# Attribute products of two edge blocks on the two halves of TensorE's rows, with three PSUM banks for the sums

## The chip, the cores and the metric

The kernel runs on one core of a Trainium2 chip. The metric is the device time of one execution in microseconds. Before the change three executions took 2860.16, 2861.39 and 2861.85 us; the median is 2861.39 us.

## The reference

A graph network of two layers over 3125 nodes with 256 features and 53125 edges with 64 attributes each. The part around the change is the message passing of the first layer, with h the layer-normed node features:

```
edge_in = concatenate([h[row], h[col], edge_attr])      # 256 + 256 + 64
msg     = relu(edge_in @ W1.T + b1) @ W2.T + b2
agg     = segment_sum(msg, row)
h_new   = GRU(agg, h)
```

After it come a mixture of experts over the nodes, a graph attention layer and a small mixture of multilayer perceptrons. The kernel multiplies h by the first two parts of W1 once per node ahead of the edges (a table for each end), so that per edge only the attribute part is left to multiply, and it applies W2 after the sum over edges, folded into the GRU's weights.

## The kernel before, in words

The edges are sorted into blocks of 128 (B) so that all edges of a block belong to one tile of 125 nodes (T); there are 440 blocks (EB). The message phase (L516 to L650) works on one block after the other. The number of the node tile that a block belongs to is read at run time from a row of numbers (m.src_tile).

For a block the five engines do this:
- SyncE (L541) loads the records of two blocks at once: the attributes into attr, 128 edges by 2 blocks by 64, and the two last words (local node number, index of the other end) into tail.
- GpSimd (L556) gathers the other end's row of 256 numbers from the table in memory into got, one indirect DMA per block (L561).
- VectorE (L572) marks the one-hot matrix of edges against the 125 nodes (L579), adds the gathered rows to the sums in PSUM (add, L587), and adds the segment sums to the accumulator (take, L595).
- ScalarE narrows the one-hot matrix to bf16 (L605), copies the two transposes out of PSUM (L612 and L613) and applies relu (L618).
- TensorE transposes the attributes of two blocks in one go (L631, even blocks only), so that attrT holds block h=0's attributes on rows 0 to 63 and block h=1's on rows 64 to 127, and the one-hot matrix of each block (L633). sum_up (L635) then forms the sum before the relu in PSUM: the attribute product (L639), and three bf16 products (L641) that pick this end's row by the one-hot matrix, the float32 table being kept as three bf16 parts. segment (L645) multiplies the one-hot matrix by the messages (L649).

The weights of the attribute product lie in m.w1c, 128 rows by 2 by 256: for h=0 on rows 0 to 63 with zeros below, for h=1 on rows 64 to 127 with zeros above. So L639 multiplies all 128 rows of attrT each time, and the zeros drop the other block:

```
nc.tensor.matmul(p_pre[b % 2][:, 0:D], attrT[b // 2 % 2][:, :], w[:, b % 2, :], start=True, stop=False)
```

An f32 matmul of the program comes out as two weight loads and two matmuls in the profile.

Each engine runs its own order. The helper pipelined (L41) lays out the stages of an engine with a lag in blocks: at step s TensorE does segment of block s-7, sum_up of block s-4 and turn of block s-2; VectorE does take of s-8, add of s-5, mark of s; ScalarE relu of s-6, copy of s-3, narrow of s-1. It unrolls U blocks into one body, runs the body in a hardware loop, and writes out the first two bodies and the rest by hand. Stages that need a node tile's number have the numbers of a body read into registers at its start. Buffers that go by the block within a body (got, oh, attr, tail) come U or U/2 times, so U is also how far loads and gathers can run ahead. PSUM has eight banks, all used: two for p_t (transposed attributes), two for p_oh, two for p_pre (sums), two for p_seg.

Engines wait for each other by counting semaphores (marked, thinned, turned, copied, pre, added, relued, summed, taken). sum_up of block q waits until block q is copied and until q-1 blocks are added, which frees its bank of p_pre.

The phase after it (gru_phase, L668) uses TensorE with matmuls of 128 rows (L709) and, once per output part, with a matmul of only 2 rows (L710), in turn, per node tile.

Of the kernel before, what the change touches and what calls it, by code (L numbers as in the profile page):

```python
# [9 lines left out]
ALU = mybir.AluOpType  # L10
# [4 lines left out]
N, D = 3125, 256  # L15
E = 53125
EA = 64
T = 125
NT = N // T
B = 128  # L20
# [4 lines left out]
REC = EA + 2  # L25

EB = (E + (B - 1) * NT) // B
U = 20
EB += -EB % 8

PB = (E + (2 * B - 1) * NT) // (2 * B)
# [8 lines left out]

def pipelined(eng, n, stages, U=2, row=None):  # L41

# [3 lines left out]
    most = max(st[0] for st in stages)  # L46
    first, end = (most + 2 * U - 1) // U, n // U
    if end - first < 2:
# [3 lines left out]
    back += -back % 4  # L52
    ahead = U - min((lag for lag, _ in looking), default=0)

# [32 lines left out]
def after(eng, sem, count):  # L87

    if not isinstance(count, int) or count > 0:
        eng.wait_ge(sem, count)  # L90


class Pool_:


    last = None
# [419 lines left out]
def message_phase(nc, m, recs, b_table, shared=None):  # L516

    with phase(nc, shared) as a:
        w = m.w1c
        attr = [a.sb(f"m_attr{b}", [B, 2, EA]) for b in range(U // 2)]  # L520
        tail = [a.sb(f"m_tail{b}", [B, 2, 2]) for b in range(U // 2)]
        got = [a.sb(f"m_got{b}", [B, D]) for b in range(U)]
        oh = [a.sb(f"m_oh{b}", [B, T]) for b in range(U)]
        thin = [a.sb(f"m_thin{b}", [B, T], BF16) for b in range(4)]
        attrT = [a.sb(f"m_attrT{b}", [2 * EA, B]) for b in range(2)]
        ohT = [a.sb(f"m_ohT{b}", [T, B], BF16) for b in range(4)]
        msg = [a.sb(f"m_msg{b}", [B, D + 1]) for b in range(4)]
        p_t = [a.ps(f"m_pt{b}", [B, 512]) for b in range(2)]
        p_oh = [a.ps(f"m_poh{b}", [T, 1024], BF16) for b in range(2)]
        p_pre = [a.ps(f"m_pre{b}", [B, 512]) for b in range(2)]  # L530
        p_seg = [a.ps(f"m_seg{b}", [T, 512]) for b in range(2)]
        rec_in = [a.sem(f"m_rec_in{b}") for b in range(U // 2)]
        got_in = m.indirect_sems(U)
        thinned, zeroed = a.sem("m_thinned"), a.sem("m_zeroed")
        marked, turned, copied, pre, added, relued, summed, taken, cleared = (
            a.sem("m_" + s) for s in ("marked", "turned", "copied", "pre", "added", "relued", "summed", "taken", "cleared"))
        block = a.block()

        @block.sync
        def _(sp):  # L540
            def load(k, b):  # L541
                q = U * k + 2 * b
                for h in range(2):
                    after(sp, got_in[2 * b + h], 16 * k)
                    sp.sem_inc(m.tick, 1)
                after(sp, turned, q + 1 - U + 1)
                sp.sem_inc(m.tick, 1)
                two = recs[bass.ds(q * B, 2 * B), :].rearrange("(h p) c -> p h c", h=2)
                with nc.allow_non_contiguous_dma(reason="two words of each record"):
                    sp.dma_start(tail[b][:, :, :], two[:, :, EA:REC]).then_inc(rec_in[b], 16)  # L550
                sp.dma_start(attr[b][:, :, :], two[:, :, 0:EA]).then_inc(rec_in[b], 16)
            pipelined(sp, EB // 2, [(0, load)], U // 2)

        @block.gpsimd
        def _(pool):
            def gather(k, b):  # L556
                q = U * k + b
                pool.wait_ge(rec_in[b // 2], 32 * (k + 1))
                after(pool, added, q - U + 1)
                pool.sem_inc(m.tick, 1)  # L560
                nc.gpsimd.indirect_dma_start(  # L561
                    out=got[b][:, :], out_offset=None, in_=b_table,
                    in_offset=bass.IndirectOffsetOnAxis(ap=tail[b // 2][:, b % 2, 1:2].bitcast(U32), axis=0)
                ).then_inc(got_in[b], 16)
            pipelined(pool, EB, [(0, gather)], U)

        @block.vector
        def _(dve):
            for b in range(4):
                nc.vector.memset(msg[b][:, D:D + 1], 1.0).then_inc(cleared, 1)  # L570

            def mark(k, b):  # L572
                q = U * k + b
                dve.wait_ge(rec_in[b // 2], 32 * (k + 1))
                after(dve, summed, q - U + 1)
                if isinstance(k, int) and q < 5:
                    nc.vector.memset(m.acc[:, 5 * q:5 * q + 5, 0:D + 1], 0.0).then_inc(zeroed, 1)
                    nc.vector.memset(m.acc[:, 5 * q:5 * q + 5, D + 1:D + 2], 1.0)
                nc.vector.tensor_scalar(oh[b][:, :], m.ramp[:, 0:T], tail[b // 2][:, b % 2, 0:1], None,  # L579
                                        ALU.is_equal).then_inc(marked, 1)  # L580

            def add(k, b):
                q = U * k + b
                dve.wait_ge(pre, q + 1)
                dve.wait_ge(got_in[b], 16 * (k + 1))
                after(dve, summed, q - 3)
                nc.vector.tensor_tensor(msg[b % 4][:, 0:D], p_pre[b % 2][:, 0:D], got[b][:, :], ALU.add).then_inc(added, 1)  # L587

            def take(k, b, t):
                q = U * k + b  # L590
                dve.wait_ge(summed, q + 1)
                dve.wait_ge(zeroed, 5)
                after(dve, taken, q)
                sums = tile_of(m.acc, t)[:, 0:D + 1]
                nc.vector.tensor_tensor(sums, sums, p_seg[b % 2][:, 0:D + 1],  # L595
                                        ALU.add).then_inc(taken, 1)
            pipelined(dve, EB, [(8, take, NT - 1), (5, add), (0, mark)], U, m.src_tile)

        @block.scalar
        def _(act):  # L600
            def narrow(k, b):
                q = U * k + b
                act.wait_ge(marked, q + 1)
                after(act, turned, q - 3)
                nc.scalar.copy(thin[b % 4][:, :], oh[b][:, :]).then_inc(thinned, 1)  # L605

            def copy(k, b):
                q = U * k + b
                act.wait_ge(turned, q + 1)
                after(act, pre, q - 2 if b % 2 == 0 else q - 3)  # L610
                if b % 2 == 0:
                    nc.scalar.copy(attrT[b // 2 % 2][:, :], p_t[b // 2 % 2][:, 0:B])  # L612
                nc.scalar.copy(ohT[b % 4][:, :], p_oh[b % 2][:, 0:B]).then_inc(copied, 1)  # L613

            def relu(k, b):
                q = U * k + b
                act.wait_ge(added, q + 1)
                nc.scalar.activation(msg[b % 4][:, 0:D], msg[b % 4][:, 0:D], ACT.Relu).then_inc(relued, 1)  # L618
            pipelined(act, EB, [(6, relu), (3, copy), (1, narrow)], U)

        @block.tensor
        def _(pe):
            pe.wait_ge(cleared, 4)

            def turn(k, b):
                q = U * k + b
                pe.wait_ge(thinned, q + 1)
                after(pe, copied, q - 1)
                if b % 2 == 0:
                    pe.wait_ge(rec_in[b // 2], 32 * (k + 1))  # L630
                    nc.tensor.transpose(p_t[b // 2 % 2][:, 0:B], attr[b // 2][:, :, :].rearrange("p h a -> p (h a)"),  # L631
                                        m.ident[:, :])
                nc.tensor.transpose(p_oh[b % 2][:, 0:B], thin[b % 4][:, :], m.ident_b[:, :]).then_inc(turned, 1)  # L633

            def sum_up(k, b, t):  # L635
                q = U * k + b
                pe.wait_ge(copied, q + 1)
                after(pe, added, q - 1)
                nc.tensor.matmul(p_pre[b % 2][:, 0:D], attrT[b // 2 % 2][:, :], w[:, b % 2, :], start=True, stop=False)  # L639
                for i in range(3):  # L640
                    last = nc.tensor.matmul(p_pre[b % 2][:, 0:D], ohT[b % 4][:, :],  # L641
                                            tile_of(m.a, t)[:, i * D:(i + 1) * D], start=False, stop=(i == 2))
                last.then_inc(pre, 1)

            def segment(k, b):  # L645
                q = U * k + b
                pe.wait_ge(relued, q + 1)
                after(pe, taken, q - 1)
                nc.tensor.matmul(p_seg[b % 2][:, 0:D + 1], oh[b][:, :], msg[b % 4][:, :], start=True, stop=True).then_inc(summed, 1)  # L649
            pipelined(pe, EB, [(7, segment), (4, sum_up, NT - 1), (2, turn)], U, m.src_tile)  # L650
# [1633 lines left out]
```

## Time and profile before

| what | value |
|---|---|
| median of three executions | 2861.39 us |
| the profiled execution | 2861.97 us |
| its span, first to last instruction | 2860.1 us |
| TensorE's mean granted clock (1 is 2.4 GHz) | 0.846 |
| TensorE busy with matmuls, share of the span | 75% |
| VectorE, ScalarE, GpSimd busy | 59%, 37%, 65% |
| attribute product L639, matmuls | 880, busy 263.5 us |
| segment product L649, matmuls | 880, busy 285.8 us |
| bf16 products L641, matmuls | 1320, busy 217.8 us |

In the profile PE stands for TensorE's matmuls, PEld for its weight loads (which can lie beside matmuls), DVE for VectorE, ACT for ScalarE, POOL for GpSimd, SP for SyncE. A row in order of time gives the start and the length in microseconds, then engine, line, operation and what is written from what. A length of matmuls includes their latency, so the distance from one start to the next is what tells how long one holds the array. "issue" is time in which an engine waited for nothing that the profile shows.

### The profile page before, as it was taken

What the parts mean: (1) busy time and instruction counts of PE and PEld (TensorE: products, weight loads), DVE (VectorE), ACT (ScalarE), POOL (GpSimd) and SP (SyncE); (2) the same over time, 40 slices, a digit from 0 to 9 for tenths busy, and PEclk for the clock granted to TensorE, in tenths of its full rate; (3) what the DMA queues carried; (4) which work ended last, traced back from release to release, by engine and by line L of the source; (5) the groups of instructions that cost most, each with busy time, mean ns of one, the idle gap of its engine ahead of it and who ended that gap; (6) DMA issues with size and microseconds to landing.
All of it is one profiled execution on the core that took longest, in us unless ns stands there. A gap on an engine that the chain in (4) does not pass through costs nothing. (4 is left out here: it accounts for less than half of the span.)

```text
span 2860.1 us, 53359 instructions
## 1 busy us (share of the span) xinstructions
PE 2146.7 (75%) x10465; PEld 1587.0 (55%) x10466; DVE 1687.2 (59%) x5601; ACT 1060.4 (37%) x3564; POOL 1870.3 (65%) x1990
## 2 busy tenths in 40 slices
PE   1007698559999999999475999996567666666787
PEld 0002233248888888844474999994355555555455
DVE  8817870047777777757421222224488888887556
ACT  0002011036666666622201333334444545444532
POOL 3767777767766666567457777775577777776320
PEclk9559555579999999999557999997698988888899
DMA  7343344435544444524622111113444444447000
GB/s 258 69 99 95 80 92 95 84 89 130 126 119 117 118 119 116 90 71 153 251 63 63 38 36 36 37 37 90 98 106 106 106 106 104 105 107 124 4 15 31
DMA packets 404079, 270.47 MB, mean 95 GB/s; under 512 B 313359, under 2 KB 352337, under 8 KB 402930
## 3 DMA queue, kind: packets, MB, share of 16 engines
q0 software_dynamic: 82816, 146.48, 20.3%
q1 hardware_dynamic: 310046, 106.05, 15.6%
q10 hardware_dynamic: 11092, 16.66, 2.0%
q14 instruction: 93, 0.76, 0.1%
q8 instruction: 32, 0.52, 0.1%
HBM read 198.17 MB, written 70.14 MB: 94 GB/s over the span
## 5 line engine op out<-in xcount | busy, mean ns | idle before, releaser
L1149 POOL DMA_INDIRECT sb_a_got<-scratch_table,sb_a_rec x464 | 449.4, 968 | 160.5 <-issue 120.0
L561 POOL DMA_INDIRECT sb_m_got<-scratch_b_table,sb_m_tail x440 | 416.5, 947 | 194.6 <-issue 115.0
L1702 POOL DMA_INDIRECT scratch_recs<-sb_rec,sb_ss_pos x384 | 369.1, 961 | 132.2 <-issue 120.3
L1268 PE MATMUL ps_a_po<-sb_a_got,sb_a_probT 128*125 128x258 f32 x928 | 291.8, 442 | 178.4 <-issue 116.4
L380 POOL DMA_INDIRECT scratch_recs<-sb_sd_rec,sb_sd_pos x288 | 287.6, 998 | 100.8 <-issue 86.1
L1268 PEld LDWEIGHTS ps_a_po<-sb_a_got,sb_a_probT 128*125 128x125 f32 x928 | 177.9, 213 | 230.8 <-issue 159.5
L649 PE MATMUL ps_m_seg<-sb_m_msg,sb_m_oh 128*125 128x257 f32 x880 | 285.8, 407 | 11.2 <-issue 10.9
L639 PE MATMUL ps_m_pre<-sb_w1c,sb_m_attrT 128*128 128x256 f32 x880 | 263.5, 381 | 0.4 <-ACT sb_m_ohT L613 0.4
L587 DVE TENSOR_TENSOR sb_m_msg<-ps_m_pre,sb_m_got 128x256 f32<-128x256 f32 x440 | 186.6, 424 | 98.6 <-PE ps_m_pre L641 93.9
L595 DVE TENSOR_TENSOR sb_acc<-sb_acc,ps_m_seg 125x257 f32 x440 | 186.3, 423 | 57.8 <-issue 33.2
L1080 ACT ACTIVATE sb_e_hid<-ps_e_ph,sb_b1s 128x128 f32<-128x128 f32 x448 | 121.6, 382 | 265.5 <-PE ps_e_ph L1051 260.7
L1233 ACT ACTIVATE sb_a_score<-sb_a_score,sb_a_top 125x256 f32<-125x256 f32 x232 | 117.8, 508 | 275.2 <-DVE sb_peak L1202 217.9
L641 PE MATMUL ps_m_pre<-sb_a,sb_m_ohT 125*128 x1320 | 217.8, 273 | 0.0
L1051 PEld LDWEIGHTS ps_e_ph<-sb_e_tokT,sb_e_wg 128*128 128x128 f32 x1792 | 212.3, 195 | 8.3 <-ACT sb_e_tokT L1073 5.5
L1051 PE MATMUL ps_e_ph<-sb_e_tokT,sb_e_wg 128*128 128x128 f32 x1792 | 212.8, 278 | 4.9 <-ACT sb_e_tokT L1073 3.7
L1102 DVE TENSOR_TENSOR sb_e_ans<-ps_e_py,sb_e_b 128x256 f32<-128x256 f32 x56 | 23.8, 425 | 311.0 <-PE ps_e_py L1061 311.0
L1061 PE MATMUL ps_e_py<-sb_w2s,sb_e_hid 128*128 x896 | 202.5, 379 | 0.0
L618 ACT ACTIVATE sb_m_msg<-sb_m_msg 128x256 f32<-128x256 f32 x440 | 185.4, 421 | 25.8 <-DVE sb_m_msg L587 25.1
L639 PEld LDWEIGHTS ps_m_pre<-sb_w1c,sb_m_attrT 128*128 128x128 f32 x880 | 167.7, 191 | 25.1 <-ACT sb_m_ohT L613 0.6
L1061 PEld LDWEIGHTS ps_e_py<-sb_w2s,sb_e_hid 128*128 128x128 f32 x896 | 166.0, 190 | 20.3
L641 PEld LDWEIGHTS ps_m_pre<-sb_a,sb_m_ohT 125*128 125x128 bf16 x1320 | 129.2, 98 | 70.3 <-issue 0.8
L1171 DVE TENSOR_SCALAR sb_a_mark<-sb_a_mark,sb_a_got 128x125 f32<-128x125 f32 x464 | 121.8, 322 | 64.2 <-DMA sb_a_got<-scratch_table,sb_a_rec 63.6
(347 smaller groups left out, 4499.8 us busy)
## 6 DMA issues: line engine op xcount, KB each, us to landing
scratch_recs<-sb_fs_blank SPq DMA_DIRECT2D x22, 660.0 KB, 10.1
sb_m_attr<-scratch_recs SPq DMA_DIRECT2D x220, 64.0 KB
sb_rec<-in_edge_attr SPq DMA_DIRECT2D x26, 512.0 KB
scratch_gates<-sb_hg_row ACTq DMA_DIRECT2D x25, 375.0 KB
sb_g_gate<-scratch_gates SPq DMA_DIRECT2D x25, 375.0 KB
sb_w1s<-in_L_ffn_W SPq DMA_DIRECT2D x8, 1024.0 KB
sb_w2s<-in_L_ffn_W SPq DMA_DIRECT2D x8, 1024.0 KB
sb_a_got<-scratch_table,sb_a_rec POOLq DMA_INDIRECT x464
```

Source lines behind the costliest of these rows:

```text
L380: nc.gpsimd.indirect_dma_start(out=recs, out_offset=bass.IndirectOffsetOnAxis(ap=pos[b][:, g:g + 1].bitcast(U32), axis=0), in_=rec[b][:, g ...
L561: nc.gpsimd.indirect_dma_start(out=got[b][:, :], out_offset=None, in_=b_table, in_offset=bass.IndirectOffsetOnAxis(ap=tail[b // 2][:, b % ...
L587: nc.vector.tensor_tensor(msg[b % 4][:, 0:D], p_pre[b % 2][:, 0:D], got[b][:, :], ALU.add).then_inc(added, 1)
L595: nc.vector.tensor_tensor(sums, sums, p_seg[b % 2][:, 0:D + 1], ALU.add).then_inc(taken, 1)
L639: nc.tensor.matmul(p_pre[b % 2][:, 0:D], attrT[b // 2 % 2][:, :], w[:, b % 2, :], start=True, stop=False)
L641: last = nc.tensor.matmul(p_pre[b % 2][:, 0:D], ohT[b % 4][:, :], tile_of(m.a, t)[:, i * D:(i + 1) * D], start=False, stop=(i == 2))
L649: nc.tensor.matmul(p_seg[b % 2][:, 0:D + 1], oh[b][:, :], msg[b % 4][:, :], start=True, stop=True).then_inc(summed, 1)
L1051: last = nc.tensor.matmul(p_h[b][j // 4][:, (j % 4) * B:(j % 4 + 1) * B], wg[b][:, i, j * B:(j + 1) * B], tokT[b][:, i, :], start=(i == 0) ...
L1061: last = nc.tensor.matmul(p_y[b][:, 0:D], hid[b][:, j, :], tile_of(w2s, e * 8 + j), start=(j == 0), stop=(j == 7))
L1149: nc.gpsimd.indirect_dma_start(out=got[b][:, h, :], out_offset=None, in_=table, in_offset=bass.IndirectOffsetOnAxis(ap=rec[b][:, h, 1:2].b ...
L1268: last = nc.tensor.matmul(p_o[b % 2][:, 0:HC], probT[b % 4][:, h * T:(h + 1) * T], got[b][:, h, :], start=(h == 0), stop=(h == 1))
L1702: nc.gpsimd.indirect_dma_start(out=recs, out_offset=bass.IndirectOffsetOnAxis(ap=at.bitcast(U32), axis=0), in_=rec[b][:, g, :], in_offset= ...
```

## The change

The attribute products of an even block and of the odd block after it are both issued in the even block's sum_up. Each takes its own 64 rows of attrT and of the weights (rows 0 to 63 and rows 64 to 127), and goes to its own PSUM bank. p_pre has three banks instead of two, and p_t one instead of two. The odd block's sum_up issues only its three bf16 products, and the wait for added stands in the even block's alone. U goes from 20 to 24, a multiple of 3 and of 4, so the bank numbers repeat from body to body; with U grows the number of buffers of got, oh, attr and tail; the loop then runs 16 bodies of 24 blocks, and 8 blocks are written out behind it.

```
--- before.py
+++ after.py
@@ -25,7 +25,7 @@
 REC = EA + 2
 
 EB = (E + (B - 1) * NT) // B
-U = 20
+U = 24
 EB += -EB % 8
 
 PB = (E + (2 * B - 1) * NT) // (2 * B)
@@ -525,9 +525,9 @@
         attrT = [a.sb(f"m_attrT{b}", [2 * EA, B]) for b in range(2)]
         ohT = [a.sb(f"m_ohT{b}", [T, B], BF16) for b in range(4)]
         msg = [a.sb(f"m_msg{b}", [B, D + 1]) for b in range(4)]
-        p_t = [a.ps(f"m_pt{b}", [B, 512]) for b in range(2)]
+        p_t = a.ps("m_pt", [B, 512])
         p_oh = [a.ps(f"m_poh{b}", [T, 1024], BF16) for b in range(2)]
-        p_pre = [a.ps(f"m_pre{b}", [B, 512]) for b in range(2)]
+        p_pre = [a.ps(f"m_pre{b}", [B, 512]) for b in range(3)]
         p_seg = [a.ps(f"m_seg{b}", [T, 512]) for b in range(2)]
         rec_in = [a.sem(f"m_rec_in{b}") for b in range(U // 2)]
         got_in = m.indirect_sems(U)
@@ -584,7 +584,7 @@
                 dve.wait_ge(pre, q + 1)
                 dve.wait_ge(got_in[b], 16 * (k + 1))
                 after(dve, summed, q - 3)
-                nc.vector.tensor_tensor(msg[b % 4][:, 0:D], p_pre[b % 2][:, 0:D], got[b][:, :], ALU.add).then_inc(added, 1)
+                nc.vector.tensor_tensor(msg[b % 4][:, 0:D], p_pre[b % 3][:, 0:D], got[b][:, :], ALU.add).then_inc(added, 1)
 
             def take(k, b, t):
                 q = U * k + b
@@ -609,7 +609,7 @@
                 act.wait_ge(turned, q + 1)
                 after(act, pre, q - 2 if b % 2 == 0 else q - 3)
                 if b % 2 == 0:
-                    nc.scalar.copy(attrT[b // 2 % 2][:, :], p_t[b // 2 % 2][:, 0:B])
+                    nc.scalar.copy(attrT[b // 2 % 2][:, :], p_t[:, 0:B])
                 nc.scalar.copy(ohT[b % 4][:, :], p_oh[b % 2][:, 0:B]).then_inc(copied, 1)
 
             def relu(k, b):
@@ -628,17 +628,21 @@
                 after(pe, copied, q - 1)
                 if b % 2 == 0:
                     pe.wait_ge(rec_in[b // 2], 32 * (k + 1))
-                    nc.tensor.transpose(p_t[b // 2 % 2][:, 0:B], attr[b // 2][:, :, :].rearrange("p h a -> p (h a)"),
+                    nc.tensor.transpose(p_t[:, 0:B], attr[b // 2][:, :, :].rearrange("p h a -> p (h a)"),
                                         m.ident[:, :])
                 nc.tensor.transpose(p_oh[b % 2][:, 0:B], thin[b % 4][:, :], m.ident_b[:, :]).then_inc(turned, 1)
 
             def sum_up(k, b, t):
                 q = U * k + b
                 pe.wait_ge(copied, q + 1)
-                after(pe, added, q - 1)
-                nc.tensor.matmul(p_pre[b % 2][:, 0:D], attrT[b // 2 % 2][:, :], w[:, b % 2, :], start=True, stop=False)
+                if b % 2 == 0:
+                    after(pe, added, q - 1)
+                    for h in range(2):
+                        half = slice(h * EA, (h + 1) * EA)
+                        nc.tensor.matmul(p_pre[(b + h) % 3][:, 0:D], attrT[b // 2 % 2][half, :], w[half, h, :],
+                                         start=True, stop=False)
                 for i in range(3):
-                    last = nc.tensor.matmul(p_pre[b % 2][:, 0:D], ohT[b % 4][:, :],
+                    last = nc.tensor.matmul(p_pre[b % 3][:, 0:D], ohT[b % 4][:, :],
                                             tile_of(m.a, t)[:, i * D:(i + 1) * D], start=False, stop=(i == 2))
                 last.then_inc(pre, 1)
```

## Rows read from the trace of the kernel before

**Rows 1.** Busy time in stretches; beside each engine its time and its instructions.
```profile
core 0: us, PE busy (x) PEld busy (x) DVE busy (x) ACT busy (x) POOL busy (x), PEclk, DMA share, GB/s
700.00:800.00 100.00, 97.75 (x607) 80.88 (x606) 74.07 (x214) 63.44 (x251) 73.77 (x78) 1.00 0.51 127
1100.00:1200.00 100.00, 97.78 (x607) 80.87 (x606) 74.24 (x216) 63.68 (x252) 64.83 (x69) 1.00 0.57 112
```
**Rows 2.** Waits from 640 to 1180 us: total, times, longest.
```profile
POOL sb_m_got L561 <- issue: 105.2, 299, 0.8
ACT sb_m_attrT L612 <- PE ps_m_poh L633: 98.7, 168, 0.6
DVE sb_m_msg L587 <- PE ps_m_pre L641: 82.6, 332, 0.4
PEld ps_m_seg L649 <- issue: 13.9, 19, 0.8
PE ps_m_seg L649 <- issue: 10.4, 19, 0.6
```
**Rows 3.** TensorE's matmuls in order of time over two blocks: start us, us.
```profile
802.75 0.59 PE L639 MATMUL ps_m_pre<-sb_w1c,sb_m_attrT 128*128 128x256 f32 x2
803.18 0.49 PE L641 MATMUL ps_m_pre<-sb_a,sb_m_ohT 125*128 x3
803.51 0.27 PE L631 MATMUL ps_m_pt<-sb_ident,sb_m_attr 128*128 128x128 f32 x1
803.62 0.22 PE L633 MATMUL ps_m_poh<-sb_ident_b,sb_m_thin 128*125 128x128 bf16 x1
803.68 0.65 PE L649 MATMUL ps_m_seg<-sb_m_msg,sb_m_oh 128*125 128x257 f32 x2
804.16 0.59 PE L639 MATMUL ps_m_pre<-sb_w1c,sb_m_attrT 128*128 128x256 f32 x2
804.60 0.49 PE L641 MATMUL ps_m_pre<-sb_a,sb_m_ohT 125*128 x3
...
804.99 0.65 PE L649 MATMUL ps_m_seg<-sb_m_msg,sb_m_oh 128*125 128x257 f32 x2
805.47 0.59 PE L639 MATMUL ps_m_pre<-sb_w1c,sb_m_attrT 128*128 128x256 f32 x2
```
**Rows 4.** Weight loads of the attribute and bf16 products: shortest, median, longest ns.
```profile
L639 PEld LDWEIGHTS ps_m_pre<-sb_w1c,sb_m_attrT x880: 186/190/338, 606.2 to 1219.9; 128*128 128x128 f32 x176
L641 PEld LDWEIGHTS ps_m_pre<-sb_a,sb_m_ohT x1320: 95/98/151, 606.8 to 1220.5; 125*128 125x128 bf16 x189
```
**Rows 5.** TensorE in order of time in the next phase, at L710.
```profile
1293.61 0.59 PE L709 MATMUL ps_g_prz<-sb_fold,sb_g_sT 128*125 128x512 f32 x1
...
1294.13 0.18 PEld L710 LDWEIGHTS ps_g_prz<-sb_fold_rows,sb_g_cT 2*125 2x125 f32 x1 [0.76 <-issue]
...
1294.66 0.59 PE L710 MATMUL ps_g_prz<-sb_fold_rows,sb_g_cT 2*125 2x512 f32 x1
...
1295.18 0.18 PEld L709 LDWEIGHTS ps_g_pn<-sb_fold,sb_g_sT 128*125 128x125 f32 x1 [0.76 <-issue]
...
1295.50 0.38 PE L709 MATMUL ps_g_pn<-sb_fold,sb_g_sT 128*125 128x256 f32 x1
```
**Rows 6.** Waits of TensorE's weight loads from 1240 to 1350 us.
```profile
PEld ps_g_prz L710 <- issue: 17.6, 23, 0.9
PEld ps_g_pn L709 <- issue: 17.5, 23, 0.8
```
**Rows 7.** GpSimd's gathers and one add of VectorE in order of time.
```profile
803.37 0.94 POOL L561 DMA_INDIRECT sb_m_got<-scratch_b_table,sb_m_tail  x1 [0.95 <-DVE sb_m_msg L587]
...
803.90 0.42 DVE L587 TENSOR_TENSOR sb_m_msg<-ps_m_pre,sb_m_got 128x256 f32<-128x256 f32 x1 [0.42 <-PE ps_m_pre L641]
...
804.62 0.95 POOL L561 DMA_INDIRECT sb_m_got<-scratch_b_table,sb_m_tail  x1 [0.30 <-issue]
```
**Rows 8.** Busy time in a stretch of the next phase, columns as above.
```profile
1260.00:1280.00 20.00, 20.00 (x62) 8.66 (x60) 14.22 (x34) 5.79 (x16) 14.98 (x18) 1.00 0.28 81
```

More of the change, by code:

```diff
@@ L27 @@
 EB = (E + (B - 1) * NT) // B
-U = 20
+U = 24
 EB += -EB % 8
@@ L527, in message_phase @@
         msg = [a.sb(f"m_msg{b}", [B, D + 1]) for b in range(4)]
-        p_t = [a.ps(f"m_pt{b}", [B, 512]) for b in range(2)]
+        p_t = a.ps("m_pt", [B, 512])
         p_oh = [a.ps(f"m_poh{b}", [T, 1024], BF16) for b in range(2)]
-        p_pre = [a.ps(f"m_pre{b}", [B, 512]) for b in range(2)]
+        p_pre = [a.ps(f"m_pre{b}", [B, 512]) for b in range(3)]
         p_seg = [a.ps(f"m_seg{b}", [T, 512]) for b in range(2)]
@@ L586, in add @@
                 after(dve, summed, q - 3)
-                nc.vector.tensor_tensor(msg[b % 4][:, 0:D], p_pre[b % 2][:, 0:D], got[b][:, :], ALU.add).then_inc(added, 1)
+                nc.vector.tensor_tensor(msg[b % 4][:, 0:D], p_pre[b % 3][:, 0:D], got[b][:, :], ALU.add).then_inc(added, 1)
             def take(k, b, t):
@@ L611, in copy @@
                 if b % 2 == 0:
-                    nc.scalar.copy(attrT[b // 2 % 2][:, :], p_t[b // 2 % 2][:, 0:B])
+                    nc.scalar.copy(attrT[b // 2 % 2][:, :], p_t[:, 0:B])
                 nc.scalar.copy(ohT[b % 4][:, :], p_oh[b % 2][:, 0:B]).then_inc(copied, 1)
@@ L630, in turn @@
                     pe.wait_ge(rec_in[b // 2], 32 * (k + 1))
-                    nc.tensor.transpose(p_t[b // 2 % 2][:, 0:B], attr[b // 2][:, :, :].rearrange("p h a -> p (h a)"),
+                    nc.tensor.transpose(p_t[:, 0:B], attr[b // 2][:, :, :].rearrange("p h a -> p (h a)"),
                                         m.ident[:, :])
@@ L637, in sum_up @@
                 pe.wait_ge(copied, q + 1)
-                after(pe, added, q - 1)
-                nc.tensor.matmul(p_pre[b % 2][:, 0:D], attrT[b // 2 % 2][:, :], w[:, b % 2, :], start=True, stop=False)
+                if b % 2 == 0:
+                    after(pe, added, q - 1)
+                    for h in range(2):
+                        half = slice(h * EA, (h + 1) * EA)
+                        nc.tensor.matmul(p_pre[(b + h) % 3][:, 0:D], attrT[b // 2 % 2][half, :], w[half, h, :],
+                                         start=True, stop=False)
                 for i in range(3):
-                    last = nc.tensor.matmul(p_pre[b % 2][:, 0:D], ohT[b % 4][:, :],
+                    last = nc.tensor.matmul(p_pre[b % 3][:, 0:D], ohT[b % 4][:, :],
                                             tile_of(m.a, t)[:, i * D:(i + 1) * D], start=False, stop=(i == 2))
```

## The prediction

> **What bounds the kernel now.** Device times reach from 2860.16 to 2861.85 us, so a difference under 0.2% (5.7 us) can't be told from none. I read busy time by stage first. The stage that the diff touches runs its 440 blocks from about 606 to 1223 us of the span. In it TensorE is busy 98 us in each 100, against 74 to 75 on VectorE, 64 on ScalarE and 65 to 74 on GpSimd, at full clock [rows 1]. So the stage is as long as TensorE's own sequence. The waits of its steady part say the same: VectorE and ScalarE wait for the sums and the transposes, GpSimd for its issue, while TensorE's only entry is 10.4 us ahead of the segment matmul, in 19 pieces that fall where the loop turns [rows 2]. What TensorE saves or adds here moves everything behind it one for one, since the next phase's first transposes read the finished sums.
>
> Then TensorE in order of time, over two blocks [rows 3]. From 802.75 to 805.47 a pair takes 2.72 us. An attribute product (L639) of one block comes as two matmuls of 256 columns and takes 0.43 us to the start of L641 (802.75 to 803.18), so 0.216 each, 0.864 for the pair's four. The three bf16 products (L641) take 0.33, the transposes (L631, L633) 0.11 and 0.06, and the segment matmuls 0.48. Nothing is lost between any of them: while one matmul streams, the next one's weights load, which the loads' 0.19 us (f32) and 0.10 us (bf16) [rows 4] would otherwise show as holes.
>
> **The change, part by part.**
> 1. The attribute products. Each block now contracts 64 rows instead of 128 of which 64 were zeros. The count stays: per pair four weight loads and four matmuls of 256 columns. A matmul's stream time goes by its columns, not its rows: in the next phase a 2-row matmul of 512 columns takes as long as a 128-row one (0.43 us, below). So the gain can come only from block h=1 on the lower half of the array running beside block h=0 on the upper. The issue order is a1, a2 (upper), b1, b2 (lower). a2 must follow a1 on the same rows, b2 must follow b1; only b1 can lie beside a2. That makes three steps instead of four: minus 0.216 per pair.
>
> 2. Entering and leaving the half array. The trace of before has no 64-row matmul; the nearest rows are the 2-row matmuls (L710) of the next phase, between matmuls of 128 rows [rows 5]. The last 128-row matmul of 512 columns starts at 1293.61 and has streamed by 1294.04. The 2-row load begins only at 1294.13, after 0.09 us, and isn't hidden: the second 2-row matmul starts at 1294.66, so the first began to stream 0.43 earlier, at 1294.23. Entering cost 1294.23 - 1294.04 = 0.20 us. Back: streamed at 1295.09, load at 1295.18, second matmul at 1295.50, so the first at 1295.28: 0.19 us. The waits show that this repeats each time, up to 0.9 us idle on the load side [rows 6]. The change enters and leaves once per pair. Entering: 0.20, same type of weights. Leaving goes to L641, whose bf16 load takes half an f32 load: 0.09 of emptying plus an exposed load between 0.01 (0.10 less the 0.09 by which the bf16 load is shorter) and 0.10 (as f32). I take 0.03, near the lower end, since the load's own row is that much shorter. Leaving: 0.12. Together +0.32 per pair; bounds 0 (if 64 rows don't behave as 2 rows do) and 0.39.
> By the Trainium skill (TensorEngine Tiling (Array Packing), Key Properties) changing the tiling mode, not just the tile, drains the array. That speaks against a design that goes in and out once per pair, and the 0.09 us ahead of the two loads agrees with it; by that rule both borders stay in the sum, and where it doesn't hold for 64 rows the time is rival F's. The same page (Theoretical Speedup) gives up to two times for a contraction of at most 64; by that the pair's four matmuls would take two steps, which is rival E.
>
> 3. Waits and banks. The wait for the adds now stands once per pair, with the same count as the even block's before, so nothing new is waited for. VectorE's add of block q-2 ends at 804.32 while the products of q start at 805.47, some 1.1 us to spare [rows 3, 7]. One bank p_t in place of two: the transpose of q already waits until block q-2 is copied, and that copy comes ahead of it on ScalarE, so the one bank costs nothing. Odd and even blocks become uneven (some 0.87 and 1.95 us); VectorE (0.75 x 2.72 = 2.0 us per pair) and ScalarE (1.7) fit below either, as an average, and lags of several blocks cover the unevenness. If that cover went, the segment matmul would wait for relu or take: I see no row for it and price it at 0.
>
> 4. U = 24. The loop turns 16 times instead of 20; 40 (then 48) blocks stand ahead of it, and 8 blocks behind it. A turn costs TensorE the 13.9 us / 19 = 0.73 us that its weight loads wait there [rows 2]; four fewer are -2.9 us. Each turn now reads 28 numbers instead of 24; were all of the cost theirs, 16 x 0.73 x 28/24 = 13.6 against 20 x 0.73 = 14.6, -1.0 us. I take -2. More gather buffers give nothing while TensorE is the bound.
>
> **Sum.** Per pair: -0.216 + 0.32 = +0.10 us; times 220 pairs = +22.9, rounded with the loop's -2 to +20 us. The profiled execution took 2861.97 us with a span of 2860.1; the median is 2861.39. On the median: 2881 us. The case's own range comes from the exposed bf16 load: +17 to +36, so 2878 to 2898.
>
> **Rivals.**
> - F, faster: 64-row matmuls go in and out without emptying the array. Place: the two borders of each pair; price: 0.32 x 220 = 70 us less than forecast; it decides below 0.216 us for both borders together, where the sign turns. Then 220 x 0.216 = 47.5 us are gained, and with -2: 2812. For it: no 64-row row exists; 2 rows may be a special case. Against: [rows 5, 6]. GpSimd sets a floor right there: gathers not held up by others start 1.25 us apart (803.37 to 804.62) [rows 7], 2.50 per pair against 2.72 - 0.22 = 2.50.
> - E, faster: borders as forecast, but all four matmuls in two steps: -0.432 + 0.32 = -0.11 per pair, -25 - 2: 2835. Against: each product's two matmuls stand next to each other in the program, and a2 can't start before a1 has streamed.
> - B, slower still: b1's weights load only once a2 has begun, as every load in this trace begins with the start of the matmul ahead. Then b1 starts a load's 0.10 us (1294.13 to 1294.23) behind a2: +0.10 x 220 = 23 more, 2904. Both B and the forecast fit the rows; in the forecast the lower half is free, so its load needn't wait.
> - C, slower: no overlap at all, four steps and two borders: +0.32 x 220 = +70, -2: 2929.
> - D, the change doesn't do what it says: the products run as before on the whole array, no border, no overlap: -2: 2859, no difference.
> - The clock: TensorE would have to stay idle more. In the phase with the 2-row matmuls it stays at full clock (1.00) with the same borders [rows 8], so I give this nothing.
>
> **Chances.** Forecast 0.34: it needs the border cost seen twice in the trace and the overlap of one matmul in four. B 0.18, C 0.12: the same border, less overlap. D 0.10. E 0.10. F 0.16, since the border cost is carried over from 2 rows to 64. Slower by over 0.2%: 0.34 + 0.18 + 0.12 = 0.64; within: 0.10; faster: 0.26. The range takes in E (2835) below and C (2929) above, with a few us of slack, 2832 to 2932, and leaves F out. The slower cases alone (0.64) span 2878 to 2932.
>
> **What the profile after would show.** Right: a hole in TensorE's weight loads ahead of the upper product and ahead of the bf16 product that follows the lower one, once per pair each, under the waits for "issue"; from the last segment matmul's stream end to the first product's second matmul some 0.2 us more than 0.216; the lower product's first matmul starting within 0.02 us of the upper's second; pair 2.82 us; the body of 24 blocks at 12 x 2.82 + 0.75 = 34.6 us, and the phase about 20 us longer. B shows b1 0.10 us behind a2; C shows b1 0.216 behind a2 and a pair of 3.04; E shows a pair near 2.6; F shows no holes and a pair of 2.50, with GpSimd waiting no more for buffers but setting the pace; D shows 128 rows still. I'm wrong in the sign if the two borders together cost under 0.216 us, or if more than one matmul in four is hidden.

## The result and the profile after

Four executions of the changed kernel took 2828.61 to 2834.95 us, median 2831.68; the kernel before beside them 2861.62. The ratio is 0.9896, 95% interval 0.9879 to 0.9913: 30 us or 1.0% faster. The forecast was 2881 us, slower, with a range of 2832 to 2932: the sign was wrong, and the median lies 0.3 us below the range. The likeliest case failed; rival E (2835 us, chance 0.10) is what happened. The changed kernel measured once more beside the kernel before (run 9) came out 27 us faster.

The profiled execution took 2828.61 us with a span of 2826.8. First the stage, in stretches (columns as in [rows 1]):

```profile
core 0: us, PE busy (x) PEld busy (x) DVE busy (x) ACT busy (x) POOL busy (x), PEclk, DMA share, GB/s
700.00:800.00 100.00, 97.52 (x635) 64.31 (x634) 71.94 (x226) 66.19 (x263) 75.90 (x80) 1.00 0.53 130
1080.00:1180.00 100.00, 98.03 (x639) 64.94 (x640) 72.20 (x226) 65.70 (x261) 58.99 (x63) 1.00 0.53 104
```

The full clock and a TensorE busy 98 us in 100 have stayed, as in [rows 1]. The phase gets through more blocks: 226 instructions of VectorE in 100 us against 214. VectorE is still at 72, so TensorE is the bound as before. The waits of the stage (total, times, longest) answer to [rows 2]:

```profile
ACT sb_m_attrT L612 <- PE ps_m_poh L633: 138.0, 175, 0.8
DVE sb_m_msg L587 <- PE ps_m_pre L645: 97.2, 175, 0.7
PEld ps_m_pre L645 <- issue: 63.0, 190, 0.3
PEld ps_m_pre L642 <- ACT sb_m_ohT L613: 49.7, 148, 0.3
PEld ps_m_seg L653 <- issue: 15.7, 16, 1.0
PEld ps_m_pre L642 <- issue: 14.1, 42, 0.3
PE ps_m_seg L653 <- ACT sb_m_msg L618: 11.9, 15, 0.9
```

The first two lines are the other engines waiting for TensorE, as before. New are 63.0 us ahead of the loads of L645 in 190 waits, and 49.7 + 14.1 us ahead of the loads of L642 (the attribute product's new line) in 148 + 42 waits: 190 each, once per pair, 0.33 and 0.34 us. Most of the second group is put down to ScalarE's copy, but that copy isn't what held them: the load side is idle for the same 0.34 us where "issue" is named (below). These are the two borders. And the last cost of the loop's turn has grown from 13.9 us in 19 waits to 15.7 in 16. The last line is the same cost of the turn on the matmuls' side (10.4 us in 19 waits before). ScalarE's relu is named there, but not as its cause: at the turn near 822 us that relu ended at 822.50, and the matmul started at 823.17.

TensorE in order of time over a pair answers to [rows 3]:

```profile
802.02 0.70 PE L642 MATMUL ps_m_pre<-sb_w1c,sb_m_attrT 64*128 64x256 f32 x4
802.65 0.50 PE L645 MATMUL ps_m_pre<-sb_a,sb_m_ohT 125*128 x3
802.99 0.27 PE L631 MATMUL ps_m_pt<-sb_ident,sb_m_attr 128*128 128x128 f32 x1
803.10 0.22 PE L633 MATMUL ps_m_poh<-sb_ident_b,sb_m_thin 128*125 128x128 bf16 x1
803.16 0.65 PE L653 MATMUL ps_m_seg<-sb_m_msg,sb_m_oh 128*125 128x257 f32 x2
803.64 0.49 PE L645 MATMUL ps_m_pre<-sb_a,sb_m_ohT 125*128 x3
...
804.03 0.65 PE L653 MATMUL ps_m_seg<-sb_m_msg,sb_m_oh 128*125 128x257 f32 x2
804.61 0.70 PE L642 MATMUL ps_m_pre<-sb_w1c,sb_m_attrT 64*128 64x256 f32 x4
805.25 0.50 PE L645 MATMUL ps_m_pre<-sb_a,sb_m_ohT 125*128 x3
```

The pair goes from 802.02 to 804.61, 2.59 us instead of 2.72. The four matmuls of L642 hold 0.63 us (802.02 to 802.65), borders included, where the four of L639 took 2 x 0.43. The rest is unchanged: 0.34, 0.11, 0.06, 0.48.

The borders, from the loads and from the matmuls in a narrow window:

```profile
804.61 0.19 PEld L642 LDWEIGHTS ps_m_pre<-sb_w1c,sb_m_attrT 64*128 64x128 f32 x2 [0.34 <-issue]
...
805.24 0.11 PEld L645 LDWEIGHTS ps_m_pre<-sb_a,sb_m_ohT 125*128 125x128 bf16 x2 [0.33 <-issue]
```

```profile
804.61 0.49 PE L642 MATMUL ps_m_pre<-sb_w1c,sb_m_attrT 64*128 64x256 f32 x2
...
804.93 0.38 PE L642 MATMUL ps_m_pre<-sb_w1c,sb_m_attrT 64*128 64x256 f32 x2
805.25 0.28 PE L645 MATMUL ps_m_pre<-sb_a,sb_m_ohT 125*128 x1
```

The segment product's last matmul (second of the two from 804.03) starts at 804.30 and has streamed its 257 columns by 804.52; the loads of L642 start at 804.61 (0.09 after), both halves' at once (x2), and the second matmuls at 804.93, so the first ones began to stream 0.216 earlier, at 804.715: entering cost 0.20. They have streamed by 805.15, and L645's load starts at 805.24, again 0.09 after. Two matmuls ("x2") start at 804.61 and two at 804.93: **two steps of 0.216, not three**. What is left for leaving follows from the pair: 2.593 (median over the phase) - 2.720 + 4 x 0.216 - 2 x 0.216 = 0.305 for both borders, 0.20 and 0.105. The trace gives the second one directly too: L645's second matmul starts at 805.37, so its first, 0.11 long, began to stream at 805.26, 0.11 after 805.15.

Over the phase: 220 x (0.432 - 0.305) = 28 us gained. From the first to the last segment product it runs 584.0 us against 610.4, 26.4 less; the difference to 28 is the loop, below. The remaining 3 to 4 us of the 30 lie in stages whose code is the same (the phase starts 3 us earlier, which is from the stages ahead of it); they are of the size by which executions of one kernel differ. In run 9, the same kernel again, the phase starts 4 us later (first transpose at 606.1 instead of 602.0 us) and is as short (583.6 us), and the gain is 27 us.

One more thing shows in this trace: GpSimd's gathers often start only 1.25 to 1.27 us apart, held up by nothing but their own issue (for instance at 819.06, 820.31 and 821.58). That is some 2.5 us per pair against 2.593, so by this estimate only some 0.09 us per pair, 20 us in all, could still be gained on TensorE before GpSimd sets the pace.

### The profile page after: what moved, and what is told of

Same layout as the page of the kernel before. It is cut to its first block and busy times, and to the rows that moved or that the text cites. A ratio compares the mean times of both kernels' runs of the same rounds, so it can differ in the third digit from the quotient of the medians.

```text
span 2826.8 us, 52936 instructions
## 1 busy us (share of the span) xinstructions
PE 2107.9 (75%) x10465; PEld 1469.1 (52%) x10466; DVE 1648.6 (58%) x5601; ACT 1059.5 (37%) x3564; POOL 1871.5 (66%) x1990
## 5 line engine op out<-in xcount | busy, mean ns | idle before, releaser
L645 PE MATMUL ps_m_pre<-sb_a,sb_m_ohT 125*128 x1320 | 219.9, 275 | 0.0
L645 PEld LDWEIGHTS ps_m_pre<-sb_a,sb_m_ohT 125*128 125x128 bf16 x1320 | 111.3, 98 | 112.2 <-issue 73.9
L605 ACT CAST sb_m_thin<-sb_m_oh 128x125 bf16<-128x125 f32 x440 | 134.9, 307 | 69.7 <-DVE sb_m_oh L579 69.6
L642 PE MATMUL ps_m_pre<-sb_w1c,sb_m_attrT 64*128 64x256 f32 x880 | 155.6, 431 | 0.4 <-ACT sb_m_ohT L613 0.4
```

The source lines that it names most:

```text
L645: last = nc.tensor.matmul(p_pre[b % 3][:, 0:D], ohT[b % 4][:, :], tile_of(m.a, t)[:, i * D:(i + 1) * D], start=False, stop=(i == 2))
```

## The experiments

Every ratio is against the kernel before on the same chip, with its 95% interval. That kernel took 2858.15 us beside runs 1 to 4, 2865.93 beside 5 to 8 and 2858.61 beside 9 to 11, so times of different groups are compared by their ratios. The pair is the median distance of segment products two blocks apart.

**1. u24_alone**, the kernel before with

```
-U = 20
+U = 24
```

> The kernel before with U = 24 and nothing else. Theory (the gain is the side-by-side streaming alone, and the longer body costs): a pair of blocks stays at 2.72 us, a turn of the loop costs TensorE 1.03 us x 16 instead of 0.76 x 20, so +1 us, 2862 to 2864 us. My prediction's term 4 would give -2 us, 2860. Rival (a good part of the gain comes from the deeper buffers): 2840 to 2855 us.

Ratio 1.0001 (0.9991 to 1.0011), 2860.46 us; both the +1 and the -2 us of the expectation lie within that. Pair 2.720; 24 blocks repeat every 33.67 us, so a turn costs 33.67 - 12 x 2.72 = 1.03 us, where before it cost 27.96 - 10 x 2.72 = 0.76. The deeper buffers bring nothing. The turns tell +1 from -2 us: 16 x 1.03 = 16.5 against 20 x 0.76 = 15.3, +1.2 us.

**2. whole_rows**, the changed kernel with

```
-                        half = slice(h * EA, (h + 1) * EA)
-                        nc.tensor.matmul(p_pre[(b + h) % 3][:, 0:D], attrT[b // 2 % 2][half, :], w[half, h, :],
+                        nc.tensor.matmul(p_pre[(b + h) % 3][:, 0:D], attrT[b // 2 % 2][:, :], w[:, h, :],
```

> The changed kernel with both attribute products of an even block's step left on all 128 rows with the zero-padded weights: same order, same three banks, same U, no half array. Theory: no border and no overlap, a pair takes 2.72 us again, 2860 to 2864 us. Rival (the gain comes from the new order and the third bank, which would take waits away): a pair under 2.65 us and 2830 to 2850 us.

Ratio 0.9991 (0.9980 to 1.0002), 2856.43 us beside 2858.15, pair 2.72. In order of time:

```profile
803.79 1.03 PE L641 MATMUL ps_m_pre<-sb_w1c,sb_m_attrT 128*128 128x256 f32 x4
804.65 0.49 PE L644 MATMUL ps_m_pre<-sb_a,sb_m_ohT 125*128 x3
804.98 0.27 PE L631 MATMUL ps_m_pt<-sb_ident,sb_m_attr 128*128 128x128 f32 x1
805.10 0.22 PE L633 MATMUL ps_m_poh<-sb_ident_b,sb_m_thin 128*125 128x128 bf16 x1
805.15 0.65 PE L652 MATMUL ps_m_seg<-sb_m_msg,sb_m_oh 128*125 128x257 f32 x2
805.64 0.49 PE L644 MATMUL ps_m_pre<-sb_a,sb_m_ohT 125*128 x3
```

The four whole matmuls hold 0.86 us (803.79 to 804.65), no border. New order, third bank, single p_t, uneven blocks and U = 24 together change nothing that can be told from none: all of the gain is in the half array.

**3. same_half**, the changed kernel with

```
-                        half = slice(h * EA, (h + 1) * EA)
-                        nc.tensor.matmul(p_pre[(b + h) % 3][:, 0:D], attrT[b // 2 % 2][half, :], w[half, h, :],
+                        half = slice(0, EA)
+                        nc.tensor.matmul(p_pre[(b + h) % 3][:, 0:D], attrT[b // 2 % 2][half, :], w[half, 0, :],
```

> The changed kernel with both products on rows 0 to 63 (the odd block gets the even block's attributes, so the odd blocks' own attributes are left out; same count and shape of matmuls). Theory (the two halves stream at the same time, and the borders to the half array cost 0.30 us per pair): the four matmuls come one after the other, the pair takes 2.59 + 0.43 = 3.02 us, 220 x 0.43 = 95 us more than the changed kernel, about 2926 us. Rival (borders are free and overlap is one matmul in four): the pair takes 2.72 us, 2860 us. Rival (both): borders shrink and pair near 2.85.

This kernel leaves out the odd blocks' own attributes; the number and the shapes of the matmuls are those of the changed kernel. Ratio 1.0204 (1.0188 to 1.0220), 2919.44 us; pair 3.018 as the theory had it (3.02).

```profile
803.67 0.65 PE L653 MATMUL ps_m_seg<-sb_m_msg,sb_m_oh 128*125 128x257 f32 x2
804.25 1.13 PE L642 MATMUL ps_m_pre<-sb_w1c,sb_m_attrT 64*128 64x256 f32 x4
805.30 0.50 PE L645 MATMUL ps_m_pre<-sb_a,sb_m_ohT 125*128 x3
```

From 804.25 to 805.30 the four matmuls now hold 1.05 us instead of 0.63. So 64 rows stream no faster than 128, the overlap is worth 0.43 us per pair, and the borders cost 3.018 - 2.720 = 0.30.

**4. apart**, the kernel before with

```
-                nc.tensor.matmul(p_pre[b % 2][:, 0:D], attrT[b // 2 % 2][:, :], w[:, b % 2, :], start=True, stop=False)
+                half = slice(b % 2 * EA, (b % 2 + 1) * EA)
+                nc.tensor.matmul(p_pre[b % 2][:, 0:D], attrT[b // 2 % 2][half, :], w[half, b % 2, :], start=True, stop=False)
```

> The kernel before (U = 20, two banks) with each block's product on its own 64 rows, in its own step: half the rows, nothing side by side. Theory: each block pays both borders, 0.30 us, and gains nothing, a block takes 1.36 + 0.30, the pair 3.33 us, 440 x 0.305 = +134 us, about 2995 us. Rival (64 rows are by themselves cheaper, or the border is cheap where it isn't 2 rows): 2862 us or less.

Ratio 1.2564 (1.2544 to 1.2583), 3594.35 us: 736 us more, not 134. Theory and rival both missed. Stretches (busy of each engine, then granted clock):

```profile
610.00:700.00 90.00, 90.00 (x252) 48.27 (x251) 30.95 (x89) 25.71 (x105) 41.59 (x44) 0.50 0.31 80
800.00:900.00 100.00, 100.00 (x279) 53.54 (x278) 33.97 (x98) 28.43 (x115) 30.22 (x32) 0.50 0.21 54
1600.00:1800.00 200.00, 200.00 (x554) 107.04 (x554) 68.06 (x197) 56.52 (x228) 61.41 (x65) 0.50 0.22 54
```

The granted clock stands at 0.50, the lower of its two levels (1.2 GHz), in every stretch of the phase, though matmuls are under way 100 us in 100 (a matmul's length includes its latency, so the borders don't show as idle time). The pair takes 6.15 us.

**5. apart_late** asks why. The same, but in the bodies written out by hand the product stays whole:

```
-                half = slice(b % 2 * EA, (b % 2 + 1) * EA)
+                half = slice(0, 2 * EA) if isinstance(k, int) else slice(b % 2 * EA, (b % 2 + 1) * EA)
```

> The kernel with each block's 64-row product in its own step, where the granted clock stayed at 0.50 for the whole phase, but with whole-row products in the bodies written out ahead of the loop (40 blocks), in which the clock has risen to full. Theory (the loop's own stream of work is what keeps the clock down): after the loop begins the clock falls back to 0.50 and stays, blocks take 3.07 us, about 3560 us. Rival (the low clock only lasts because the phase starts in it): the clock stays at 1.00, blocks take 1.66 us (pair 3.33), about 2985 us, and the price of two borders per block is 0.30 us.

Ratio 1.0372 (1.0335 to 1.0409), 2972.30 us. My theory fell, the rival held:

```profile
600.00:620.00 20.00, 6.20 (x24) 4.59 (x25) 8.14 (x24) 3.61 (x15) 7.59 (x8) 0.51 0.39 79
620.00:660.00 40.00, 40.00 (x250) 33.32 (x250) 30.68 (x89) 26.14 (x105) 30.25 (x33) 1.00 0.56 133
700.00:900.00 200.00, 200.00 (x1022) 116.38 (x1021) 123.68 (x362) 106.63 (x420) 115.68 (x124) 1.00 0.42 101
1100.00:1300.00 200.00, 200.00 (x1022) 116.41 (x1021) 123.75 (x362) 106.60 (x420) 112.58 (x119) 1.00 0.42 98
```

While the products are whole the clock rises to 1.00 (by 620 us); with the lone 64-row products, from 666 us on, it stays there in every stretch read. In order of time:

```profile
802.54 0.70 PE L640 MATMUL ps_m_pre<-sb_w1c,sb_m_attrT 64*128 64x256 f32 x2
803.17 0.50 PE L642 MATMUL ps_m_pre<-sb_a,sb_m_ohT 125*128 x3
803.51 0.28 PE L631 MATMUL ps_m_pt<-sb_ident,sb_m_attr 128*128 128x128 f32 x1
803.62 0.22 PE L633 MATMUL ps_m_poh<-sb_ident_b,sb_m_thin 128*125 128x128 bf16 x1
803.68 0.65 PE L650 MATMUL ps_m_seg<-sb_m_msg,sb_m_oh 128*125 128x257 f32 x2
804.26 0.70 PE L640 MATMUL ps_m_pre<-sb_w1c,sb_m_attrT 64*128 64x256 f32 x2
```

One block holds 802.54 to 804.26, with 0.63 us for L640 where a whole product takes 0.43. The pair is 3.317: 2.72 + 2 x 0.30. So the borders cost the same 0.30 us around a single product of 64 rows, and the same loop runs at either level of the clock, by what it began with. What exactly keeps the clock from rising in apart isn't settled. Half rows alone aren't enough: same_half has as many half-row matmuls per pair, from the start of the phase too, but goes in and out of the half array once per pair where apart does it twice, and its clock rose:

```profile
614.00:620.00 6.00, 6.00 (x26) 3.90 (x25) 2.36 (x7) 1.83 (x8) 4.48 (x6) 0.68 0.46 124
620.00:630.00 10.00, 10.00 (x59) 6.95 (x57) 6.67 (x22) 6.21 (x27) 7.56 (x9) 1.00 0.48 126
```

So the second visit per pair may be what matters; no run changes that alone.

**6 and 7. split_grouped and split_alternated** test the step that failed. The changed kernel with, in place of the loop over h,

```
+                    for h, j in ((0, 0), (0, 1), (1, 0), (1, 1)):
+                        half, c = slice(h * EA, (h + 1) * EA), slice(j * B, (j + 1) * B)
+                        nc.tensor.matmul(p_pre[(b + h) % 3][:, c], attrT[b // 2 % 2][half, :], w[half, h, c],
+                                         start=(j == 0), stop=False)
```

and, for the second, the order ((0, 0), (1, 0), (0, 1), (1, 1)).

> The changed kernel with each attribute product cut into two of 128 columns, issued in the order upper half, upper half, lower half, lower half. This tests the rule that my sum rested on, that a product of the lower half waits in program order behind one of the upper half that itself waits. Theory (each half takes its own matmuls as they become free, whatever lies ahead for the other half): still two streams side by side, pair 2.59 us, at most 0.03 more, time within 0.3% of the changed kernel, about 2830 us. Rival (issue in order): the upper half's second product holds back the lower half's first by its first product's stream of 0.21 us, pair 2.80 us, about 2876 us.

> The same four products of 128 columns in the order upper, lower, upper, lower. Both theories: side by side, pair 2.59 us, about 2830 us. A pair of 2.65 us or more here would show that the cut itself (eight weight loads instead of four) costs, and would be taken off the grouped order's time.

Ratios 0.9929 (0.9905 to 0.9953), 2842.48 us, and 0.9911 (0.9882 to 0.9939), 2841.68 us, beside 2865.93; the changed kernel's was 0.9896 and 0.9913. Grouped:

```profile
803.05 0.65 PE L653 MATMUL ps_m_seg<-sb_m_msg,sb_m_oh 128*125 128x257 f32 x2
803.63 0.72 PE L642 MATMUL ps_m_pre<-sb_w1c,sb_m_attrT 64*128 64x128 f32 x8
804.28 0.50 PE L645 MATMUL ps_m_pre<-sb_a,sb_m_ohT 125*128 x3
```

Alternated:

```profile
803.97 0.65 PE L653 MATMUL ps_m_seg<-sb_m_msg,sb_m_oh 128*125 128x257 f32 x2
804.54 0.71 PE L642 MATMUL ps_m_pre<-sb_w1c,sb_m_attrT 64*128 64x128 f32 x8
805.19 0.50 PE L645 MATMUL ps_m_pre<-sb_a,sb_m_ohT 125*128 x3
```

Eight matmuls of 128 columns hold 0.65 us in either order (803.63 to 804.28, 804.54 to 805.19), and the pairs are 2.613 and 2.607, where issue in order would have given 2.80. So the lower half's first product didn't wait behind the upper half's second, which stands ahead of it in the program: in both orders tried each half took its own matmuls as it became free. The cut itself costs 0.01 to 0.02 us per pair.

**8. u12**, the changed kernel with

```
-U = 24
+U = 12
```

> The changed kernel with U = 12. Theory (a turn of the loop costs TensorE the time that its read of U numbers, 0.068 us each, outlasts the work queued ahead; 0.76 us with 20 and 1.03 us with 24): with 12 numbers a turn costs 0.2 us, 34 turns 7 us instead of 16 x 1.03 = 16.5, so 9 us less than the changed kernel, about 2820 us, ratio to before 0.986. Rival (a fixed cost per turn of some 0.7 us or more): 34 turns cost 25 us or more, 2838 us or above. Rival (12 gather buffers are too few): TensorE waits for the gathered rows, pair above 2.6 us, 2835 us or above.

Ratio 0.9874 (0.9852 to 0.9897), 2829.65 us beside 2865.93; pair 2.593. The phase is 575.0 us, 9.0 less than 584.0. Twelve blocks repeat every 15.75 us, so a turn costs 0.19 us; in the changed kernel 24 blocks repeat every 32.14 us, 1.03 us a turn. The read of the tile numbers at a turn shows why (line 58 on TensorE's queue; shortest, median, longest ns), before with 20 numbers:

```profile
L58 PEldq TENSOR_LOAD <-sb_src_tile x23: 337/1364/1385, 603.7 to 1214.4; - x23
```

After, with 24:

```profile
L58 PEldq TENSOR_LOAD <-sb_src_tile x19: 851/1620/1637, 600.3 to 1174.6; - x19
```

And with 12:

```profile
L58 PEldq TENSOR_LOAD <-sb_src_tile x37: 792/849/865, 605.8 to 1171.2; - x37
```

That is 64 ns per number (1620 - 1364 = 4 x 64). TensorE lives meanwhile on the work already queued, and only the part beyond it shows: in the changed kernel a read begins at 821.3 us and ends at 822.9, the matmuls queued ahead of it go on until the one that starts at 822.13, and the next one starts at 823.17. Before, a read ends at 824.5 and the next matmul starts at 824.75.

**9 to 11**, side by side on one chip: the changed kernel again, the same with U = 12, and the kernel before with U = 12 (the edits are those above).

> The changed kernel once more, beside the next two on one chip, to compare them fairly. Pair 2.593 us, body of 24 blocks 32.15 us, ratio to before 0.987 to 0.991.

> The changed kernel with U = 12 once more. Theory: 9 us less than the changed kernel in the message phase (34 turns at 0.19 us against 16 at 1.03), ratio to before 0.003 lower than the changed kernel's. Rival (what is gained in the phase is lost in the phases around it): phase 9 us shorter and the whole no shorter.

> The kernel before with U = 12 and nothing else. Theory of the turn: 34 turns at 0.2 us against 20 at 0.76, so 8 us less in the message phase, ratio to before 0.997. Together with the run of U = 24 alone it says what side by side gives by itself.

| kernel | us | ratio to before | phase us |
|---|---|---|---|
| changed | 2831.62 | 0.9913 (0.9899 to 0.9928) | 583.6 |
| changed, U = 12 | 2821.63 | 0.9877 (0.9861 to 0.9892) | 575.7 |
| before, U = 12 | 2853.00 | 0.9980 (0.9969 to 0.9990) | 604.6 |

The changed kernel with U = 12 is the best version found, 10 us under the changed one: 8 of them in the phase. Before with U = 12 gains 5.6 us (its phase is 5.8 less than 610.4, against 8 expected: its 12 blocks repeat every 16.59 us, so a turn costs 0.27 us and not 0.2). So the loop's length is a gain of its own that the change, by going to 24, went away from.

## Why the prediction was wrong, point by point

- **What bounds the kernel.** Right: TensorE's own sequence; VectorE, at 72, and GpSimd never took over.
- **Part 1, the attribute products: the step that failed.** "Only b1 can lie beside a2. That makes three steps instead of four." Measured: two steps, 0.432 us saved per pair and not 0.216. I had read the program order as the order in which the halves may work, and no row stood behind that. The one row I had on order, that a load begins only with the start of the matmul ahead (it stands under rival B), was seen within one set of rows and says nothing of two. By the Trainium skill (TensorEngine Tiling (Array Packing), Theoretical Speedup) a contraction of at most 64 gains up to two times; the trace agrees, two steps for four. A second page of the Trainium skill (TensorE: Matmul & The Clock Gate, Part 3, What overlaps and what doesn't) has matmuls start and end strictly in program order; the grouped split run, at 2.613 us where that order would cost 2.80, disagrees, and the measurement decides. The size of the miss: 0.216 x 220 = 47.5 us, nearly the whole gap of 49 between 2881 and 2832.
- **Part 2, the borders.** Right: +0.32 forecast, 0.305 measured; entering 0.20 as forecast, leaving 0.105 against 0.12, since the bf16 load leaves 0.015 exposed, at the low end of my bounds. The 2-row rows carried over to 64 rows (runs 3 and 5 give 0.30). Rival F is refuted by the same rows.
- **Part 3, waits and banks.** Right, shown by whole_rows. Blocks became uneven (0.87 and 1.72 us from one segment product to the next) without a new wait between the turns.
- **Part 4, the loop.** Wrong by 3 us: -2 forecast, +1.2 measured. I took the cost of a turn as mostly fixed, and miscounted the numbers: a body reads U, so 24 instead of 20, not 28 instead of 24. The turn is a read of 64 ns per number less what is queued ahead, so it grows faster than U.
- **The clock.** I gave it nothing, on a phase that had already risen to 1.00. For the change that held. But my reason for it, that TensorE would have to stay idle more, doesn't carry: apart, with matmuls under way all the time, stayed at 0.50 for the whole phase. That the change's own stream still rose to 1.00 was in part luck, and the range didn't cover the other case.
- **The chances.** The sign hung on whether the overlap exceeds 0.32 us, and I had both sizes, 0.216 and 0.432, in the text. With no row to tell them apart, 0.10 for E against 0.34 was too sure.

With the two wrong terms at their measured size the sum is 220 x (-0.432 + 0.305) + 1.2 = -26.7, 2835 us; the phase gave -26.4.

## What to carry to other kernels

- Two contractions of 64 on the two halves of TensorE's rows took the time of one here, in both orders of issue that were tried. Each visit to the half array cost 0.30 us, so it pays only where more than 0.30 us of streaming is put beside other streaming per visit; half rows with nothing beside them lost 0.30 us per visit, and in apart the clock as well.
- Where a loop turns, look for the read of its run-time numbers. If it outlasts what the engine has queued, a shorter body that reads fewer numbers per turn can be faster than a longer one.

## What the runs showed of the hardware that I had not expected

- The halves don't wait for each other in program order (pair 2.613 against 2.80).
- The same loop ran at a granted clock of 0.50 for a whole phase of some 1340 us when it began there, and at 1.00 for some 665 us when the clock had risen during whole-row products ahead of it: 3594 against 2972 us. In both, matmuls are under way all the time.
